# The first Sinkhorn steps of a quarter move to the end of the quarter before it, and VectorE mixes the fourth stream of the tiles that are mixed ahead

## What was changed

VectorE's `first` is split into `first_logits` and `first_sums`, which with the first iteration now stand near the end of a quarter, for quarter q + 2; ScalarE's `sink_first` is split likewise and put between the copies of the transposed rows. VectorE mixes all four streams of the four tiles mixed ahead, and GpSimd's `last_stream` is left for the other four. On VectorE `absorb` goes behind `normalise(q, 2)`, and `norm(q, 5)` behind the tiles mixed ahead; on ScalarE `sink_absorb` goes ahead of the second group. GpSimd's `finish` calls and inverse deviations change their order at a quarter's end.

```diff
@@ GpSimd
-            for t in range(GT):
-                last_stream(0, t, 0, RING)
-                if t:
-                    low_row(0, t - 1)
-            low_row(0, GT - 1)
+            low_rows(0, 0)
 ...
                 inverse_deviation(n + 4, 4)
-                inverse_deviation(n + 5, 5)
-                for t in range(GT):
-                    ahead(t)
-                    if more and not prepares and t:
-                        low_row(q + 1, t - 1)
-                if prepares:
-                    low_rows(q + 1, 0)
-                elif more:
-                    low_row(q + 1, GT - 1)
+                finish(n + 4, 4)
                 if prepares:
                     inverse_rms(q + 2, RING + LOOPT * (q + 1), 0)
                     inverse_rms(q + 2, RING + LOOPT * (q + 1), 1)
+                if more:
+                    low_rows(q + 1, 0)
+                inverse_deviation(n + 5, 5)
                 inverse_deviation(n + 6, 6)
-                finish(n + 4, 4)
+                finish(n + 5, 5)
+                finish(n + 6, 6)
                 inverse_deviation(n + 7, 7)
-                for t in range(GT + 1, QT):
-                    finish(n + t, t)
+                finish(n + 7, 7)
@@ ScalarE
-                        if more and (g, c) == (1, ABSORB_AT):
-                            sink_absorb(q + 1)
 ...
                         high_rows(q, 1)
                         for j in range(GT):
                             parts(q, 1, j)
+                        if more:
+                            sink_absorb(q + 1)
                 if prepares:
                     high_rows(q + 1, 0)
                     for j in range(GT):
                         parts(q + 1, 0, j)
-                    sink_first(q + 2)
+                        if j == 1:
+                            sink_logits(q + 2)
+                        if j == 2:
+                            sink_kernel(q + 2)
@@ VectorE
                 mixing_start(q, t)
+                width = NS if t < GT else DS
                 for j in range(NS + 1):
-                    for i in range(DS):
-                        mixing_step(q, t, par, j, i)
+                    for i in range(width):
+                        mixing_step(q, t, par, j, i, width)
@@ VectorE, quarter
-                if more:
-                    first(q + 1)
-                    iterations(q + 1, 0, 1)
 ...
                 norm(q, 0)
                 if more:
                     softmaxes(q + 1)
+                sinkhorn(4, 1)
                 normalise(q, 0)
                 norm(q, 1)
-                sinkhorn(4, 1)
+                sinkhorn(5, 1)
                 normalise(q, 1)
-                sinkhorn(5, 1)
+                sinkhorn(6, 1)
                 norm(q, 2)
-                sinkhorn(6, 1)
-                sinkhorn(ABSORB - 1, 1)
+                sinkhorn(7, 1)
+                normalise(q, 2)
                 if more:
                     absorb(q + 1)
                 norm(q, GT - 1)
-                normalise(q, 2)
-                sinkhorn(ABSORB, 1)
+                sinkhorn(8, 1)
                 normalise(q, GT - 1)
-                sinkhorn(ABSORB + 1, 2)
+                sinkhorn(9, 1)
                 routing(q, 1)
-                sinkhorn(ABSORB + 3, UNITS - ABSORB - 5)
+                sinkhorn(10, 5)
                 norm(q, GT)
-                sinkhorn(UNITS - 2, 1)
-                norm(q, GT + 1)
-                sinkhorn(UNITS - 1, 1)
+                sinkhorn(15, 1)
+                normalise(q, GT)
                 if more:
                     last(q + 1)
-                for t in range(GT):
-                    ahead(t)
-                normalise(q, GT)
+                    for t in range(GT):
+                        mixing(q + 1, t, 1 - par, RING + YT + LOOPT * q)
+                norm(q, GT + 1)
                 norm(q, GT + 2)
                 normalise(q, GT + 1)
+                if prepares:
+                    first_logits(q + 2)
                 normalise(q, GT + 2)
+                if prepares:
+                    first_sums(q + 2)
+                    iterations(q + 2, 0, 1)
                 norm(q, GT + 3)
                 normalise(q, GT + 3)
```

More of the change, by code:

```diff
@@ L229, in adaln_ffn @@
         MIX = DS * (NS + 1)
+        MIXA = NS * (NS + 1)
         M3 = 5
@@ L261, in adaln_ffn @@
         BRANCH_AT = 4
-        ABSORB_AT = 1
         Z = 4
@@ L439, in low_rows, with last_stream @@
                     low_row(q, t)
-            def last_stream(q, t, par, y=None):
-                n = M3 * (QT * q + t)
+            def last_stream(q, t, par):
+                n = M3 * (GT * q + t - GT)
                 c = coef[:, t, :]
@@ L446, in last_stream @@
                 pool.wait_ge(coef_st, COEF * (q + 1))
[L447 to L450, removed]
+                if t > GT or not isinstance(q, int) or q:
+                    pool.wait_ge(mixed3, GT * q + t - GT)
                 hold()
@@ L453, in last_stream @@
                                    c[:, DS * NS:DS * NS + NS].unsqueeze(2).to_broadcast([P, NS, P]), ALU.mult).then_inc(m3_st, 1)
-                if y is not None:
-                    pool.wait_ge(T_ev, y)
                 pool.tensor_tensor(ys, ybr[:, t, :], c[:, 20 + DS:21 + DS].to_broadcast([P, P]), ALU.mult).then_inc(m3_st, 1)
@@ L469, in _ @@
             inverse_rms(1, 2 * L0T, 1)
-            for t in range(GT):
-                last_stream(0, t, 0, RING)
-                if t:
-                    low_row(0, t - 1)
-            low_row(0, GT - 1)
+            low_rows(0, 0)
             pool.wait_ge(ld_late, 16 * 3)
             def quarter(q, par, more, prepares):
-                y = RING + YT + LOOPT * q
                 n = QT * q
-                def ahead(t):
-                    if more:
-                        last_stream(q + 1, t, 1 - par, y)
                 for t in range(GT, QT):
@@ L818, in high_row @@
                 act.wait_ge(mixed, QT * q + t + 1)
-                act.wait_ge(mixed3, QT * q + t + 1)
+                if t >= GT:
+                    act.wait_ge(mixed3, GT * q + t - GT + 1)
                 s = slice(t % GT * P, t % GT * P + P)
@@ L858, in sink, with sink_logits, sink_kernel @@
                 nc.scalar.activation(o, i, func).then_inc(sk_act, 1)
-            def sink_first(q):
+            def sink_logits(q):
                 sink(q, 1, soft[:, :, :, :], soft[:, :, :, :], ACT.Exp)
                 sink(q, 2, kt[:, :, :, :], lzr[:, :, :, :], ACT.Exp)
+            def sink_kernel(q):
                 sink(q, 3, kep, lz[:, :, :, :], ACT.Exp)
@@ L867, in sink_absorb @@
                 sink(q, 5, kep, lz[:, :, :, :], ACT.Exp)
-            sink_first(0)
+            sink_logits(0)
+            sink_kernel(0)
             for l in range(LC):
@@ L926, in _ @@
             high_rows_and_parts(0, 0)
-            sink_first(1)
+            sink_logits(1)
+            sink_kernel(1)
             with act.Fori(0, NQ - 2) as q:
@@ L940, in hold @@
             def hold():
-                spot[0] += 1
+                spot[0] = 1 + spot[0] % 79
                 return v.memset(held[:, spot[0]:spot[0] + 1], 0.0)
@@ L1032, in _, with served, first_logits, step @@
             link(v.tensor_scalar(gsig[:, 3:4], gsig[:, 2:3], -1.0, 1.0, ALU.mult, ALU.add))
-            def first(q):
-                n = [0]
-                def step(i, wait=True):
+            n = [0]
+            def served(q, kk):
+                dve.wait_ge(sk_act, SKA * q + kk)
+            def first_logits(q):
+                n[0] = 0
+                def step(i):
                     n[0] += 1
                     i.then_inc(post, 1)
[L1041 to L1045, removed]
+                    dve.wait_ge(post, POST * q + n[0])
                 dve.wait_ge(lg_rd, q + 1)
@@ L1066, in first, with first_sums, step @@
                 v.tensor_tensor(lz[:, :, :, :], lzr[:, :, :, :], cols, ALU.subtract).then_inc(sk_ready, 1)
-                served(2)
+            def first_sums(q):
+                def step(i):
+                    n[0] += 1
+                    i.then_inc(post, 1)
+                    dve.wait_ge(post, POST * q + n[0])
+                served(q, 2)
                 step(v.tensor_reduce(red[:, 0, :, :], kt[:, :, :, :], AX.X, ALU.add))
                 step(v.reciprocal(uv[:, 0, :, :], red[:, 0, :, :]))
-                served(3)
+                served(q, 3)
                 step(v.tensor_tensor(kt[:, :, :, :], kep, uv[:, 0, :, :].unsqueeze(3).to_broadcast([P, QT, NS, NS]), ALU.mult))
@@ L1079, in softmaxes @@
                 if not isinstance(q, int) or q:
-                    dve.wait_ge(mixed3, QT * q)
+                    dve.wait_ge(mixed3, GT * q)
                 dve.wait_ge(sk_act, SKA * q + 1)
@@ L1112, in mixing_start, with mixed_to, mixing_step @@
                 hold()
-            def mixing_step(q, t, par, j, i):
+            def mixed_to(q, t):
```

(44 more changed lines are left out.)

## The program it belongs to

```python
h = einsum('bct,bcd->bdt', x, W[condition])          # 32x32 per sequence
x_norm = h * rsqrt(mean(h * h) + eps)
H_res = sinkhorn_log(x_norm @ W_res.T + H_res_base)  # 4x4 per token, 50 iterations, tau 0.1
H_pre, H_post = softmax(x_norm @ W_pre.T + ...), softmax(x_norm @ W_post.T + ...)
H_res = (1 - g) * I + g * H_res
y = einsum('btnc,btn->btc', streams(h), H_pre) @ W_branch
x = x + (H_res @ streams(h) + y * H_post)            # the "mixing": 4 streams

u = x @ w_eff.T                                      # w_eff: quantised weight and LoRA
shared = relu(u @ up_w) ** 2 @ down_w
routed = ((u @ fc1_w @ expert_w) * sum(top2(u @ gate_w))) @ fc2_w
out = x + layernorm(shared + routed) * gamma + beta
```

## Where the time went without the edit

| | us |
|---|---|
| median of 3 runs | 861.23 (861.21 to 861.91) |
| the profiled execution's own time | 863.98 |
| span of its profile | 862.3 |
| TensorE busy (matmuls) | 734.9 (85%) |
| VectorE busy | 702.2 (81%) |
| GpSimd busy | 426.7 (49%) |
| ScalarE busy | 250.6 (29%) |
| mean granted TensorE clock | 0.934 |

### Its profile

How to read it: one execution, slowest core, us unless ns; L and a number is a source line. 1 busy time by engine, 2 the same in 40 slices (tenths; PEclk the granted TensorE clock), 3 DMA queues, 4 the chain that set the end, 5 groups by cost and what they waited for, 6 DMA issues and landing times.

```text
span 862.3 us, 14026 instructions
## 1 busy us (share of the span) xinstructions
PE 734.9 (85%) x2938; PEld 491.3 (57%) x2938; DVE 702.2 (81%) x3157; ACT 250.6 (29%) x476; POOL 426.7 (49%) x546
## 2 busy tenths in 40 slices
PE   5888988028999999869999999699999779899993
PEld 3763456026756757546567575475685437556751
DVE  7899999999997999889989998899989996821013
ACT  2251345013313415323134163230341023213300
POOL 3123364267049706691398056922890459457005
PEclk9998999557999999989999999899999959999998
DMA  8211042000030100030121000200010002001001
GB/s 249 93 36 64 0 145 76 0 0 1 2 110 26 62 1 2 1 98 0 39 96 61 1 0 0 99 1 13 26 62 2 1 1 98 1 12 38 1 0 49
DMA packets 20200, 33.80 MB, mean 39 GB/s; under 512 B 3976, under 2 KB 5128, under 8 KB 20128
## 3 DMA queue, kind: packets, MB, share of 16 engines
q1 hardware_dynamic: 20128, 33.06, 11.5%
HBM read 24.66 MB, written 8.39 MB: 38 GB/s over the span
## 4 chain that ended last, share of the span: by engine, by line
DVE 37%; PE 36%; issue 21%; DVEq 3%; ACT 1%; POOL 1%; DMA 0%; POOLq 0%; ACTq 0%
PE sb L531 17%; DVE x L1121 10%; PE ub L531 9%; PE rb L531 8%; DVE uv L1150 5%; DVE red L1149 3%; DVE uv L1145 3%; DVE red L1143 2%; DVE kt L1141 2%; DVE kt L1147 2%; DVEq L1157 2%; DVE bst L1227 1%; DVE z L1225 1%; PE tb L531 1%; DVE lz L1095 0%
## 5 line engine op out<-in xcount | busy, mean ns | idle before, releaser
L531 PE MATMUL sb<-dn,rT 128*128 128x512 f32 x512 | 233.9, 604 | 0.0
L1121 DVE SCALAR_TENSOR_TENSOR x<-h,coef,x 128x128 f32<-128x128 f32 x384 | 164.8, 474 | 5.4 <-issue 4.7
L360 POOL TENSOR_TENSOR held<-none 128x1 f32<-128x1 f32 x84 | 18.8, 224 | 297.0 <-DVE mv L1230 229.8
L531 PEld LDWEIGHTS sb<-dn,rT 128*128 128x128 f32 x512 | 96.7, 192 | 101.1 <-issue 98.6
L531 PE MATMUL ub<-x1T_hi,w_hi 128*128 128x512 f32 x256 | 74.2, 413 | 19.3 <-ACT rT L892 13.4
L1149 DVE TENSOR_REDUCE red<-kt 128x16 f32<-128x64 f32 (+1 forms) x356 | 82.4, 267 | 2.5 <-DVE red L1149 0.9
L531 PE MATMUL ub<-plus,x1T_lo 128*128 128x128 f32 x128 | 30.2, 364 | 58.2 <-ACT x1T_lo L765 29.3
L912 ACT ACTIVATE rts<-rb,rw 128x512 f32<-128x512 f32 x32 | 22.0, 687 | 186.7 <-PE rb L531 186.7
L1225 DVE TENSOR_TENSOR z<-sb,rts 128x512 f32<-128x512 f32 x32 | 21.5, 672 | 65.2 <-issue 45.4
L1150 DVE RECIPROCAL uv<-red 128x16 f32<-128x16 f32 (+1 forms) x356 | 71.7, 239 | 1.6
L1145 DVE RECIPROCAL uv<-red 128x16 f32<-128x16 f32 (+1 forms) x356 | 71.7, 239 | 0.0
(11 more groups left out here) (197 smaller groups left out, 1383.6 us busy)
## 6 DMA issues: line engine op xcount, KB each, us to landing
xin<-in_x_dram SPq DMA_DIRECT2D x32, 256.0 KB, 5.0
x<-in_x_dram SPq DMA_DIRECT2D x32, 256.0 KB, 2.7
out_dram<-x SPq DMA_DIRECT2D x32, 256.0 KB, 2.0
dn<-in_L_ffn_up_w_dram SPq DMA_DIRECT2D x1, 2048.0 KB, 10.1
dn<-in_L_ffn_down_w_dram SPq DMA_DIRECT2D x1, 2048.0 KB, 10.4
h<-in_L_cond_weight_dram SPq DMA_DIRECT2D x1, 1024.0 KB, 8.7
z<-in_L_ffn_fc_w_dram SPq DMA_DIRECT2D x2, 512.0 KB, 7.7
rT<-in_L_cond_weights_dram SPq DMA_DIRECT2D x4, 64.0 KB, 4.7
```

What stands on the lines that cost most here:

```text
L531: return nc.tensor.matmul(o, lhsT=l, rhs=r, start=start, stop=stop)
L1121: v.scalar_tensor_tensor(xs, src, c, xs, ALU.mult, ALU.add).then_inc(mix, 1)
```

## Expected

The prediction took TensorE to set the end in the repeated quarters, apart from waits at two places. It summed 861.2 + 0 (boundary quarters) + 7 (third quarter) - 5.2 (very end) - 1 (first mixing) = 862 us, range 852 to 870.

## Measured

Run time went up by 1.1%.

| | before | after |
|---|---|---|
| median, us | 861.57 | 871.39 (870.07 to 873.97, 4 runs) |
| ratio to before | 1 | 1.011, 95% interval 1.0091 to 1.0129 |
| the profiled execution: time / span, us | 863.98 / 862.3 | 870.07 / 867.9 |
| TensorE, VectorE, GpSimd busy, us | 734.9, 702.2, 426.7 | 736.7, 687.1, 368.1 |

The kernel became slower, by 9.8 us by the medians. The two traces show 5.6 us of it: the profiled execution of after is the fastest of its four, and that of before is 2.4 us above the median of before.

The account below looks back on a forecast made before the run.

Parts of the forecast that it names:

- In the two boundary quarters the sums cancel: 0 us, give or take 3: First two quarters: 8.5 us saved at each boundary pays for TensorE's new middle stall of about 8 us; net 0.
- TensorE stands about 8 us: Middle of a quarter: second group's first ReLU waits behind absorb, at about 458 instead of 448.04 us; TensorE stalls 8 us.
- run 56: No run label: the forecast lets the second group's first ReLU run 56 us after the quarter's first routed product.
- 8.5 us less each: Two quarter boundaries: each loses the 6.6 us late-ReLU stall and half the 4.1 us routing wait.
- Plus 7 us: Third quarter: last shared product, about 11 us, starts only after norm(q, 5) behind the mixings; 2.4 us routing wait pays part.
- The forecast for the mixings: Third quarter: four mixings with 20 steps a tile and less contention take about the same 28 us, ending near 711 us.
- 5.2 us less: Very end: only tile 7 is left for GpSimd behind the last deviation, four operations of 1.26 us; saves 5.2 us.
- About 1 us: First mixing ahead: with GpSimd quiet it gives about 1 us.
- The strongest way to the other side: GpSimd reaches tile 2's deviation earlier or the stall is hidden; boundaries keep 8 us each, time about 850 us.

## Afterwards

### Why the prediction was wrong

The prediction said 862 us, within 852 to 870, and rated slower likeliest; the kernel took 871.4 us. The main cause of the measured outcome is where `absorb` now stands. VectorE does it only after it has normalised tile 2, and GpSimd computes that tile's deviation only behind the branch input; ScalarE does its share ahead of the second group's first ReLU; so in three quarters TensorE stood 10.2 to 10.3 us for a ReLU. With only VectorE's `absorb` put back the kernel took 853.9 us (0.9884 of the kernel before, against 1.011 with the whole change), 2.3% less; with only `absorb` moved in the kernel before it took 887.8 us (1.027). The second cost is the norm of tile 5 behind the four mixings: put back alone it gave 0.65%, and put back with `absorb` already in its old place 0.96%. With both put back the kernel took 847.8 us, 0.981 of the kernel before.

- **"In the two boundary quarters the sums cancel: 0 us, give or take 3": this step failed.** (The boundary quarters are the first two, which a further full quarter follows; a saving at the quarter's start was to pay for a new stall in its middle.) They grew by 4.3 and 2.8 us in the traces, 7.1 us where 0 was forecast. Both of its terms were mis-sized.
  - *"TensorE stands about 8 us" in the middle:* it stood 10.2 and 10.3 us, and there was more behind it. The forecast let the first ReLU of the second group run 56 us after the quarter's first `routed` product; it ran 60.0 us after (463.53 less 403.52). GpSimd came 1.5 us later than before (54.5 instead of 53.1 us after that product): the first tile's normalisation now stands behind a Sinkhorn unit on VectorE, and GpSimd waited 4.3 us for it where it had waited 0.4 us. From the end of GpSimd's deviation at 458.88 us to the second exponential at 463.32 us the chain took 4.4 us, where the forecast left about 2 us up to the ReLU. `normalise` and the two additions of `absorb` ran beside GpSimd's large operations in 1.47, 1.14 and 1.37 us; elsewhere in these traces the first takes 0.54 us and such an addition 0.29 us. The Trainium skill, "SBUF — State Buffer", section "SBUF: two separate sides", says that VectorE and GpSimd share a port pair that is held for a whole instruction, by VectorE's when it has two SBUF inputs or runs in a two-port mode. The trace of the kernel with VectorE's `absorb` put back agrees: there the same addition took 2.44 us beside a GpSimd operation of 2.39 us that had started 0.1 us ahead of it. The matmuls behind the stall also ran at the lower level of the clock: the first four took 2.07 us where 1.07 us is usual, with a granted clock of 0.50 from 464 to 466 us. The Trainium skill, "TensorE: Matmul & The Clock Gate", section "What's actually happening", knows two levels only, 1.2 and 2.4 GHz; the trace agrees with a ratio near two.
  - *"8.5 us less each" at the boundary* (the 6.6 us stall and half the routing wait): the stall at the quarter's start did vanish. The routing wait at the boundary grew, from 1.2 and 1.8 us to 3.5 and 2.1 us. The forecast halved 4.1 us of it, but the 180 us in which that was counted hold the waits at two boundaries; the two quarters had 2.2 and 2.8 us, and 1.2 and 1.8 us of that at the boundary. GpSimd's fourth stream had started 5.3 us ahead of VectorE's early mixings. Now it started level with them at the first boundary and 2.8 us behind them at the second, so that more of these mixings ran beside it. VectorE needed 21.2 and 22.5 us for the early mixings and the steps between them, which had taken 19.4 and 19.6 us. Even with `absorb` and the norm put back, the two boundary quarters were only 2.7 us shorter each than before (171.8 and 172.2 us): the routing waits were then 4.6 and 2.8 us, and the waits for the first mixed rows, 1.8 us before, were 4.2 and 4.5 us.
- **"Plus 7 us" in the third quarter, from the norm of tile 5 behind the mixings: 7.6 us, but the number was right in part by luck.** The wait was there (16.5 us for that norm). The forecast took the late `absorb` to cost nothing in this quarter, and gave the norm all of the 7 us. With both put back the quarter took 163.7 us, with only the norm put back 168.3 us, and with only `absorb` put back, on both engines, 169.3 us, against 171.5 us with the whole change. So each of them alone costs about 5 us, and together they cost 7.8 us. The forecast for the mixings was not quite the mechanism either. They took 5.4 us a tile with next to nothing beside them, 23 us in all instead of 28, since ScalarE too waited for that norm before it could start the row copies. They began 4.6 us later in the quarter, behind the late `absorb`, which cancelled the gain.
- **"5.2 us less" at the very end: right in kind.** From the last aggregate to the last GpSimd operation 9.1 us became 4.6 us, 4.5 us less. The last stretch was 6.3 us shorter. Nearly all of the rest, 1.7 us, is the clock: before, the last quarter's first `routed` product followed a 2.4 us wait, and the second followed it after 10.9 us, with a granted clock of 0.66 from 740 to 745 us; after, it followed no wait, and the distance was 9.2 us.
- **"About 1 us" at the start:** 2.8 us less. The first four mixings took 24.8 us with 20 steps a tile, and 28.0 us before with 15 steps a tile beside GpSimd's six operations for the fourth stream.
- **The remainder.** By the traces the change costs 5.6 us, by the medians 9.8 us. The profiled execution of before took 863.98 us and so lies 2.4 us above its median, that of after 1.3 us below its own. Executions of one kernel here differ by up to 3.9 us (whole change) and 5.2 us (absorb, norm and first steps put back). What decides between them was not tested.
- **The strongest way to the other side,** that GpSimd reaches the deviation sooner and the stall is hidden, did not happen; it was later. The runs show what it would have been worth: 853.9 us with VectorE's order put back.

The early first steps do pay: without them the version with both costs removed went from 847.8 to 857.2 us. The fourth stream on VectorE and GpSimd's new order were not tested apart. Together they give 0.7%, and the traces show it only in the first stretch, where the mixings became shorter, and in the last, where fewer GpSimd operations are left. All of this was outweighed by the two reorderings that came with it.

### What to carry to other kernels

When work is moved between in-order engines, follow each moved instruction to the last engine whose result it needs, over everything that stands ahead of that result in program order; here one position on VectorE put a GpSimd job of 15 us in front of ScalarE and so of TensorE, three times. Do not count a stall at a boundary as saved until the next wait in line has been sized: of the 8.5 us forecast per boundary 2.7 us were left once the two costs were gone. A read that frees a PSUM bank belongs ahead of any long block of work, not behind it. And undo two suspected costs together as well as one by one: here each hid a part of the other.

### What the runs showed of the hardware

A wait of TensorE can cost more than its length. These are the first two `routed` products of a quarter, in the kernel before and then in the kernel after:

```profile
401.97 1.20 PE L531 MATMUL rb<-w_hi,x1T_hi 128*128 128x512 f32 x4 [1.24 <-DVE glo L1210]
...
411.29 1.48 PE L531 MATMUL rb<-w_hi,x1T_hi 128*128 128x512 f32 x4
```

```profile
403.52 1.43 PE L513 MATMUL rb<-w_hi,x1T_hi 128*128 128x512 f32 x4 [3.50 <-DVE glo L1215]
...
414.42 1.48 PE L513 MATMUL rb<-w_hi,x1T_hi 128*128 128x512 f32 x4
```

After 3.5 us of waiting for the routing the second followed the first by 10.9 us, with a granted clock of 0.66 from 403 to 407 us; after 1.2 us of the same wait before the change it followed by 9.3 us, with a granted clock of 1.00. The length of the wait alone does not tell which it will be: before, a wait of 1.8 us (576.83 us) was followed by 10.9 us too, and with only the norm put back a wait of 2.1 us was followed by 9.3 us.

Small VectorE operations beside large GpSimd ones can stretch to the whole length of these. The kernel before has it already in its own `absorb`:

```profile
452.19 0.29 DVE L1095 TENSOR_TENSOR lz<-lz,lns 128x128 f32<-128x128 f32 x1 [3.37 <-ACT lns L858]
...
452.24 2.51 POOL L402 TENSOR_TENSOR xpre<-xpre,ybr 128x1024 f32<-128x1024 f32 x1
...
452.52 2.38 DVE L1098 TENSOR_TENSOR lz<-lz,lns 128x128 f32<-128x128 f32 x1
```

The addition that started ahead of the GpSimd operation took 0.29 us, and the one that started behind it 2.38 us. A chain of such small operations, as in `absorb`, is priced wrongly by the mean of its rows.
